# Pooling, attention and routed experts in one kernel: 64x64 tiles on TensorE, a four-step pipeline and a new order of work

## The diff under test

Scores and context become products of 64x64 tiles, four places of the array in turn, and G a product over 64 rows each; the copy of x that context reads is transposed into the same PSUM bank as G and evacuated with it, so VectorE's copies and the loads by DMA of the block tiles go. Scores, exponential and normalisation work in one tile in place, and context of step k runs three steps after its scores. The window scores of four pairs go to four groups of 32 columns, in three groups of 8, 8 and 16 pairs instead of four of 8; the weights stay fp32 in the first 8 of 16 rounds, and in the last 8 they are written to a DRAM scratch and read back over the partitions, after which POOL adds the two halves of each window and VectorE sums the rest. The experts' outputs are laid out with the expert innermost, the hidden layer is one fp32 product over 64 rows, tiles follow the batch halves so that no DMA gathers them, the first experts' tile begins before the last attention steps are done, and each tile is stored by ten transfers on SyncE's queue instead of two on POOL's.

The core of the diff:

```diff
+    GROUPS = [(0, 2), (8, 2), (16, 4)]
...
+        ROUNDS = {2: [8], 3: [9, 10], 4: [11], 5: [12], 6: [13], 7: [14], 8: [15]}
+        MEAN_AT = {0: 1, 5: 2, 9: 3, 12: 4, 14: 5}
+        VAR_AT = {1: 1, 5: 2, 9: 3, 12: 4, 14: 5}
...
+            def store_weights():
+                sp.wait_ge(s_wprob, 3)
+                for tile in range(4):
+                    sp.dma_start(wrows[:, tile, :, :].rearrange("s b t -> s b t"),
+                                 wexp[32 * tile:32 * tile + 8, 2, :]).then_inc(s_wrows, 16)
+            def spread_by_dma(n):
+                i = n - EARLY
+                _, _, s, tile = place(n, 0)
+                if i == 0:
+                    sp.wait_ge(s_wrows, 64)
+                after(sp, s_prodp, n - NWB + 1 if i >= NWB else 0)
                 for b2 in range(2):
+                    sp.dma_start(wb[i % NWB][b2 * F:b2 * F + F, :, :],
+                                 wrows[s, tile:tile + 2, b2, :].unsqueeze(0).to_broadcast([F, 2, T])).then_inc(s_wb[i % NWB], 16)
...
+            def store(t):
+                q, b2 = t // 2, t % 2
+                src, at = osb[t % 2], s_out[t % 2]
+                rows = o[b2, q * QP:(q + 1) * QP]
...
+                sp.wait_ge(s_fin, t + 1)
+                part(0, 0, 2 * NW)
+                part(0, 2 * NW, P)
+                part(1, P, 3 * NW)
+                part(1, 3 * NW, 5 * NW)
+                part(1, 5 * NW, 2 * P)
+                part(2, 2 * P, 6 * NW)
+                part(2, 6 * NW, FT)
...
+            def product(n):
+                after(pool, s_pool, n - 1)
+                if n >= EARLY:
+                    i = n - EARLY
+                    pool.wait_ge(s_wb[i % NWB], 32 * (i // NWB + 1))
+                    link(pool, pool.tensor_tensor(prod[:, n % 2, :, :], x_sb[:, 2 * n:2 * n + 2, :], wb[i % NWB][:, :, :], ALU.mult), s_prodp, n + 1)
+                    v = prod[:, n % 2, :, :].rearrange("p j (w k) -> p (j w) k", k=WIN)
+                    pool.tensor_tensor(v[:, :, 0:WIN // 2], v[:, :, 0:WIN // 2], v[:, :, WIN // 2:WIN], ALU.add).then_inc(s_fold, 1)
+                    return
                 pool.wait_ge(s_wcp, n + 1)
+                pool.tensor_tensor(prod[:, n % 2, 1, :], x_sb[:, place(n, 1)[0], :], wbc[:, n % 2, :], ALU.mult).then_inc(s_prodp, 1)
+            def normalise(k):
...
+            def evac_g(k):
+                after(act, s_c, k - 3)
                 for a in range(2):
                     act.wait_ge(s_g, k * 2 + (a + 1))
-                    nc.scalar.copy(G[s][:, 2 * a:2 * a + 2, :].rearrange("p c n -> p (c n)"), psG[:, a, 0:2 * G4]).then_inc(s_gev, 1)
+                    nc.scalar.copy(GX[k % 4][:, a * GX_COLS:(a + 1) * GX_COLS], psG[:, a, 0:GX_COLS]).then_inc(s_gev, 1)
...
+            def window_sum(n):
+                if n < EARLY:
                     dve.wait_ge(s_prod, n + 1)
+                    dve.wait_ge(s_prodp, n + 1)
+                    part = WIN
+                else:
+                    dve.wait_ge(s_fold, n - EARLY + 1)
+                    part = WIN // 2
+                nc.vector.tensor_reduce(hT[:, 2 * n:2 * n + 2, :], prod[:, n % 2].rearrange("p j (w k) -> p j w k", k=WIN)[:, :, :, 0:part],
                                         AX.X, ALU.add).then_inc(s_pool, 1)
...
-            def max_sub(k, s):
-                for a in range(2):
-                    dve.wait_ge(s_s, k * 2 + (a + 1))
-                    nc.vector.tensor_reduce(rmax[:, 8 * a:8 * a + 8], sS[:, a], AX.X, ALU.max).then_inc(s_max, 1)
-                    if a == 0:
-                        after(dve, s_c, k - 1)
-                    nc.vector.tensor_copy(XB[s][:, a, :], psS[:, a, 384:512]).then_inc(s_xb, 1)
-                after(dve, s_exp, k)
-                for a in range(2):
-                    dve.wait_ge(s_max, k * 2 + (a + 1))
-                    nc.vector.tensor_tensor(D[:, 8 * a:8 * a + 8, :], sS[:, a],
-                                            rmax[:, 8 * a:8 * a + 8].unsqueeze(2).to_broadcast([P, 8, NW]),
-                                            ALU.subtract).then_inc(s_sub, 1)
-                dve.wait_ge(s_xtr, k + 1)
-                nc.vector.tensor_copy(XB[s][:, 2:4, :], psC[:, :, 384:512]).then_inc(s_xb, 1)
...
+            def max_sub(k):
+                dve.wait_ge(s_s, k * 2 + 2)
+                sS = psS.rearrange("p h (g u) -> p h g u", u=NW)
+                link(dve, nc.vector.tensor_reduce(rmax[:, :].rearrange("p (h g) -> p h g", h=2), sS, AX.X, ALU.max), s_max, k + 1)
+                after(dve, s_t, 2 * (k - 3))
+                nc.vector.tensor_tensor(Ex[k % 4][:, :, :, :, 0:NW].rearrange("p h g c u -> p h (g c) u"), sS,
+                                        rmax[:, :].rearrange("p (h g) -> p h g", h=2).unsqueeze(3).to_broadcast([P, 2, 8, NW]),
+                                        ALU.subtract).then_inc(s_sub, 1)
...
                 link(dve, nc.vector.tensor_tensor(gate[:, :, :], lmask[:, :, :], wide(lrec[:, :]), ALU.mult), s_gate, n)
                 for j in range(3):
-                    dve.wait_ge(s_y, k * 3 + (j + 1))
-                    link(dve, nc.vector.tensor_tensor(z[:, j % 2, :, :], psY[j].rearrange("p (e c) -> p e c", e=E),
-                                                 gate[:, j, :].unsqueeze(2).to_broadcast([P, E, F]), ALU.mult),
-                         s_z, k * 3 + (j + 1))
-                    nc.vector.tensor_reduce(ysel[:, j, :], z[:, j % 2, :, :].rearrange("p e c -> p c e"), AX.X,
-                                            ALU.add).then_inc(s_ys, 1)
+                    dve.wait_ge(s_y, t * 3 + (j + 1))
+                    link(dve, nc.vector.tensor_tensor(z[:, j % 2, :, :], psY[j].rearrange("p (c e) -> p c e", e=E),
+                                                      gate[:, j, :].unsqueeze(1).to_broadcast([P, F, E]), ALU.mult),
+                         s_z, t * 3 + (j + 1))
+                    nc.vector.tensor_reduce(ysel[:, j, :], z[:, j % 2, :, :], AX.X, ALU.add).then_inc(s_ys, 1)
+                    if t == 0 and j == 0:
+                        residual(NSTEP - 1)
...
+            def score(g, s):
+                base, slots = GROUPS[g]
+                if g == 2 and s == 0:
+                    pe.wait_ge(s_wsub, 1)
+                pe.wait_ge(s_x[base // CHUNK + s], 16)
+                for j in range(4):
+                    last = mm(psScore[g][32 * j:32 * j + 32, :], wscore[:, s * 32:s * 32 + 32],
+                              x_sb[:, base + 4 * s + j, :], start=(s == 0), stop=(s == slots - 1))
+                if s == slots - 1:
                     last.then_inc(s_score, 1)
...
+            def spread_weights(n, j):
+                pair, g, s, tile = place(n, j)
+                lo = 32 * tile
+                mm(psW(n, j), sel[lo:lo + 32, s, :], wexp[lo:lo + 32, g, :], start=True, stop=True).then_inc(s_wbc, 1)
+            def early_round(n):
+                pe.wait_ge(s_wprob, place(n, 0)[1] + 1)
+                after(pe, s_prod, n - 1)
+                after(pe, s_wcp, n - 1)
+                spread_weights(n, 0)
+                spread_weights(n, 1)
...
-            def scores(k, s):
-                pe.wait_ge(s_gev, k * 2 + 2)
-                pe.wait_ge(s_xt[s], (k - s) * 32 + 64)
-                if isinstance(k, int) and k == 0:
-                    pe.wait_ge(s_wsub, NQ)
-                after(pe, s_sub, k * 2)
-                after(pe, s_xb, k * 3)
-                after(pe, s_res, k - 2)
-                for b in range(4):
-                    mm(psS[:, b // 2, (b % 2) * G4:(b % 2 + 1) * G4], XT[s][:, b, :],
-                       G[s][:, :, b * NW:(b + 1) * NW], start=True, stop=True)
-                    if b % 2 == 1:
-                        nc.tensor.transpose(psS[:, b // 2, 384:512], XT[s][:, b // 2, :], ident[:, :]).then_inc(s_s, 1)
...
+            def flip_x(k):
+                q, r0 = k // QS, 2 * (k % QS)
+                if k % QS == 0:
+                    pe.wait_ge(s_xn, q + 1)
+                    pe.wait_ge(s_swap[q], 32)
+                after(pe, s_gev, 2 * k)
+                for r in range(2):
+                    nc.tensor.transpose(psG[:, r, GW:GX_COLS],
+                                        XQ[:, q, r0 + r, :, :].rearrange("p s t -> p (s t)"), ident[:, :])
+            def make_g(k):
+                q, r0 = k // QS, 2 * (k % QS)
+                for c2 in range(2):
+                    for a in range(2):
+                        c = 2 * a + c2
+                        last = mm(psG[:, a, c2 * G4:(c2 + 1) * G4], qk[a * F:a * F + F, c * P:(c + 1) * P],
+                                  XQ[a * F:a * F + F, q, r0:r0 + 2, :, 0:NW].rearrange("p r s t -> p (r s) t"), start=True, stop=True)
+                        if c2 == 1:
+                            last.then_inc(s_g, 1)
+            def scores(k):
+                q, r0 = k // QS, 2 * (k % QS)
+                pe.wait_ge(s_gev, 2 * k + 2)
+                after(pe, s_sub, k)
+                for b2 in range(2):
```

(283 more changed lines are left out.)

904 lines of the change are left out of this document (307 added, 597 removed).

## The program it belongs to

```python
# x: (64, 64, 375), padded in time to 376
xp = x.reshape(B, F, nw, 8).transpose(0, 2, 3, 1)
weights = softmax(einsum('bwkf,of->bwko', xp, w) + b, axis=2)
h = sum(xp * weights, axis=2)                       # (64, 47, 64)

n = layernorm(h)
q = einsum('btd,hrd->bhtr', n, Q)
k = einsum('bud,hrd->bhur', n, K)
attn = softmax(einsum('bhtr,bhur->bhtu', q, k) / sqrt(64))
ctx = einsum('bhtu,bud->bhtd', attn, n)
h = h + einsum('bhtd,hde->bte', ctx, VO)

H = gelu(layernorm(h) @ W1 + b1)                    # exact gelu, HID = 256
probs = softmax(H @ Wg + bg)
assign = argmax(probs)
for e in range(8):
    out += where(assign == e, probs[:, e:e+1] * (H @ Wd[e] + bd[e]), 0)
return h + out
```

## Baseline

| | |
|---|---|
| time, median of 3 runs | 227.76 us (227.61 to 228.16) |
| time of the profiled execution | 229.09 us |
| its span in the profile | 227.3 us, 4342 instructions |
| TensorE matmul (PE), busy | 202.9 us, 89% of the span |
| TensorE weight load (PEld) | 160.4 us, 71% |
| VectorE (DVE) | 181.3 us, 80% |
| ScalarE (ACT) | 118.2 us, 52% |
| POOL | 93.7 us, 41% |
| chain that ended last | DVE 37%, PE 36%, issue 13%, ACT 7% |

### Its profile

One profiled execution on the slowest core, in us unless ns is written; L12 is line 12 of the kernel. 1 busy time (PEld: TensorE's weight loads), 2 busy tenths in 40 slices (PEclk: granted clock), 3 DMA queues, 4 the chain that ended last, 5 costly groups with the idle time before them and its releaser, 6 DMA issues.

```text
span 227.3 us, 4342 instructions
## 1 busy us (share of the span) xinstructions
PE 202.9 (89%) x1304; PEld 160.4 (71%) x1304; DVE 181.3 (80%) x392; ACT 118.2 (52%) x192; POOL 93.7 (41%) x91
## 2 busy tenths in 40 slices
PE   7898995867889998999989989896999999999890
PEld 4354643756688888988878878785877887777660
DVE  4356879979778979799798877966389999989985
ACT  2001133336558575675746747468867558555800
POOL 7503305564847522775024435343232534253520
PEclk9999998579999999999999999999999999999998
DMA  4999401111011111111111111320112122311000
GB/s 117 345 378 342 79 0 35 34 34 30 4 32 34 36 26 26 30 30 34 25 28 26 30 32 28 65 46 1 25 29 60 34 49 61 68 34 34 20 17 17
DMA packets 41212, 13.51 MB, mean 59 GB/s; under 512 B 36753, under 2 KB 40977, under 8 KB 41197
## 3 DMA queue, kind: packets, MB, share of 16 engines
q1 hardware_dynamic: 39213, 12.32, 22.8%
q0 software_dynamic: 448, 0.67, 0.9%
q10 hardware_dynamic: 1536, 0.33, 0.7%
HBM read 7.15 MB, written 0.77 MB: 35 GB/s over the span
## 4 chain that ended last, share of the span: by engine, by line
DVE 37%; PE 36%; issue 13%; ACT 7%; DMA 2%; POOL 2%; DVEq 1%; SPq 1%; ACTq 0%; POOLq 0%
DVE x_sb L824 7%; PE bank L939 6%; DVE ysel L827 6%; PE bank L856 5%; PE bank L906 5%; PE bank L951 4%; DVE rmax L708 3%; PE bank L925 3%; PE bank L892 3%; DMA x_sb<-in_x_dram 2%; PE bank L884 2%; PE bank L879 2%; DVE rsum L723 2%; DVE xn_fine L700 2%; POOL Pn L406 2%
## 5 line engine op out<-in xcount | busy, mean ns | idle before, releaser
L406 POOL TENSOR_TENSOR Pn<-Ex,rrec 128x752 f32<-128x752 f32 x16 | 23.3, 1457 | 45.5 <-DVE rrec L725 37.9
L400 POOL TENSOR_TENSOR prod<-x_sb,wbc 128x752 f32<-128x752 f32 (+1 forms) x16 | 25.3, 1584 | 36.8 <-ACT wbc L502 35.1
L906 PE MATMUL bank<-G,XT 128*128 128x188 f32 x128 | 27.9, 349 | 2.5 <-DVE XB L719 1.8
L906 PEld LDWEIGHTS bank<-G,XT 128*128 128x128 f32 x128 | 22.5, 205 | 6.0 <-issue 2.5
L827 DVE TENSOR_REDUCE ysel<-x_sb 128x64 f32<-128x512 f32 x24 | 25.4, 1058 | 0.8
L939 PE MATMUL bank<-PT,XB 128*128 128x188 f32 x128 | 24.6, 335 | 0.3
L519 ACT COPY G<-bank 128x376 f32<-128x376 f32 x32 | 14.3, 472 | 20.2 <-PE bank L892 20.2
L467 POOL TENSOR_TENSOR h_fine<-Hs,h_coarse 128x752 fp32r<-128x752 f32 x8 | 14.3, 1783 | 22.5 <-ACT h_coarse L548 18.6
L1039 PE MATMUL bank<-wd_coarse,h_coarse 128*128 128x512 f32 x48 | 22.5, 470 | 0.7 <-POOL h_fine L467 0.7
L856 PE MATMUL bank<-x_sb,wscore 128*96 128x376 f32 x64 | 21.5, 481 | 0.9 <-DMA x_sb<-in_x_dram 0.9
L939 PEld LDWEIGHTS bank<-PT,XB 128*128 128x128 f32 x128 | 20.0, 189 | 2.3 <-issue 0.5
(11 more groups left out here) (121 smaller groups left out, 455.0 us busy)
## 6 DMA issues: line engine op xcount, KB each, us to landing
x_sb<-in_x_dram SPq DMA_DIRECT2D x8, 750.0 KB, 11.2
XT<-xnT SPq DMA_DIRECT2D x64, 23.5 KB, 1.9
XG<-xn_coarse SPq DMA_DIRECT2D x32, 23.5 KB, 1.9
XG<-xn_fine SPq DMA_DIRECT2D x32, 23.5 KB, 1.9
xq<-xn_coarse SPq DMA_DIRECT2D x16, 47.0 KB, 2.1
xq<-xn_fine SPq DMA_DIRECT2D x16, 47.0 KB, 2.1
hq<-hT SPq DMA_DIRECT2D x16, 47.0 KB, 2.1
wd_sb<-in_L_ffn_Wd_dram SPq DMA_DIRECT2D x2, 256.0 KB, 7.4
```

Of the source, the lines that this page charges most:

```text
L400: pool.tensor_tensor(prod[:, s, direct:2, :], x_sb[:, at(n * 2 + direct, 2 - direct), :], wbc[:, s, direct:2, :], ALU.mult).then_inc(s_pro ...
L406: pool.tensor_tensor(Pn[s][:, :, 0:NW], Ex[:, :, :], rrec[s][:, :].unsqueeze(2).to_broadcast([P, 16, NW]), ALU.mult).then_inc(s_pn, 1)
L906: mm(psS[:, b // 2, (b % 2) * G4:(b % 2 + 1) * G4], XT[s][:, b, :], G[s][:, :, b * NW:(b + 1) * NW], start=True, stop=True)
```

## Forecast, written ahead of the run

The prediction took TensorE to set the pace of the attention stretch, with the new steps bound by several engines. Its terms: 227.8 - 27 - 12 - 3 - 1 + 5 = 190 us, range 179 to 206.

## Measured

The edit saved 10.4% of the run time.

The kernel takes 204.92 us (median of 10 runs, 203.51 to 207.95), against 227.9 us before: a ratio of 0.896 (95% interval 0.892 to 0.900). That is 23 us faster where 38 us were forecast, inside the range and near its upper end. Medians are those of all runs, while ratios and intervals leave out runs more than 1.5% above the fastest of their kernel.

What follows compares the result with a forecast made beforehand.

Steps and rivals of the forecast that it cites:

- Steps of 5.0 us, 27 us less: Attention steps: each falls from 6.7 to an estimated 5.0 us, 16 x 1.7 = 27 us less.
- Scores and context were put at 1.0 to 1.5 us: Attention steps on TensorE: with both splits into 64x64 tiles, these matmuls fall from 3.0 us to 1.0 to 1.5 us.
- G and fewer transposes: Attention steps on TensorE: the unsplit G product and fewer transposes give about another 1 us.
- bound by several engines at once: Attention steps: the estimated step of 5.0 us is limited by several engines together.
- First scores 12 us earlier: Head: fewer score matmuls, no three-way split and half the pooling deferred bring the first subtraction, at 46.47 us, about 12 us forward.
- Drain of the attention and earlier first experts' tile, 3 us less: Attention's end: the four-step drain and the earlier first expert tile together give perhaps 3 us.
- Experts 1 us less: Experts: TensorE has no idle time, 10.00 of 10 us, so VectorE's contiguous reduction saves about 1 us in all.
- Tail 5 us longer: Last store: ten transfers instead of two, at 0.60 us an issue, lengthen the tail by 5 us.
- The way to end slower: Attention steps: small matmuls do not overlap, scores and context take 6.0 us, 48 us more, ending near 245 us; slower: 0.07.

## Review

### Why the direction was right and the size too large

The change makes the kernel 23 us faster (227.9 to 204.9 us), and the main cause is the attention stretch: its 15 intervals from step to step fall from 104.4 to 79.6 us, 24.8 us less in the profiles. The head gives another 9.5 us, and what follows the attention takes 8.7 us back. TensorE set the pace of a step before (14.38 of 15 us busy) and does so after (14.57 of 15), and what it has to do in the stretch became shorter, from 95.7 to 70.7 us. The largest part of that are the 64x64 products of scores and context, which run in four places of the array at a time: 2.8 us of matmul a step became 1.45 us. With nothing changed but the order of these products, each place finishing before the next, the span rose by 16.6 us to 218.2 us in one run; that order leaves some overlap, so overlap is worth rather more than that. (It also lets consecutive products write the same bank of PSUM, which no run separates.)

The overlap is not the only source. With that order scores and context take 2.7 us a step, about as long as in the kernel before, and the stretch is still 12.8 us shorter (91.6 us). TensorE's chain shows where some of that comes from: the products that spread the weights, 0.33 us each time, have left the steps, and the transposes of x take 0.22 us instead of 0.44. No run takes this half apart. With VectorE's copies put back as 13.5 us of dead work the span rose by only 4.5 us, so VectorE's relief of these copies is the smaller part. The Trainium skill, "TensorEngine Tiling (Array Packing)", section "Key Properties", says that different tiles can load weights and multiply in parallel; the trace agrees, with 0.040 us a record where the untiled product took 0.16 us.

The prediction's points:

- Steps of 5.0 us, 27 us less: nearly right, 24.8 us, with some luck. Scores and context were put at 1.0 to 1.5 us and take 1.45 us. G and fewer transposes were to give another 1 us and give about 0.25: G takes 0.84 us where it took 0.87, and the transposes of x half of 0.44. The weights' products, which the term left out, made up for part of it. Steps were to be bound by several engines at once; the late ones are bound by TensorE alone. Twelve of 15 intervals average 4.7 us, better than forecast, but three take 7.3 to 8.1 us: waits for window sums, for a swap by DMA, and for weights whose read stood behind a waiting swap in SyncE's queue. With that read issued first, the last of them fell from 7.7 to 4.5 us and the span by 2.8 us.
- First scores 12 us earlier: 9.5 us, a size that was off. No run takes this stretch apart; it bundles the scoring, the weights without a split and the deferred pooling. The chain that ended last stands on the load of x until 23.6 us, where in the kernel before it left the load at 7.6 us.
- Drain of the attention and earlier first experts' tile, 3 us less: wrong, 1.7 us more between the last subtraction and the first experts' product. The expert block's early products were placed in TensorE's queue ahead of the attention's last ones, and one of them waited for ScalarE's table load of 1.28 us and a gelu. Moving one product back gave 1.4 us; the rest of the miss no run explains.
- Experts 1 us less: wrong, 3.5 us more. The step that failed is reading the stretch by TensorE's busy time in 10 us of it: that TensorE had no idle time there says nothing of new work and new waits. The early start moved the last projection of the attention and two late layer norms into the stretch, so TensorE has 2.3 us more to do there at full clock (59.3 us against 57.0). The two layer norms are scaled behind the mix of a tile, and the hidden layer of a later tile waits for them; moving the scaling ahead of the mix took the experts from 64.4 to 60.75 us, at a granted clock of 1.00 instead of 0.97. Some 1.6 us of that are the clock: in two runs that edited only work of the attention stretch (the copies put back, the pooling weights' read issued first) the clock stayed at 1.00 in this stretch, and it took 62.8 us. The shorter reduction (1.06 to 0.69 us each) did not shorten a tile (7.3 to 7.5 us before, 7.4 after, TensorE busy throughout), but VectorE now ends 1.4 us behind the last experts' product instead of 3.2, more than the 1 us forecast.
- Tail 5 us longer: 3.5 us. The ten transfers are there, but one is issued every 0.37 us, not every 0.60 us as read from a load at the start; the two stores that end the kernel before, on the same queue, took 0.43 and 0.45 us.
- The way to end slower, that the small products do not overlap, did not happen. Its price of 245 us does not follow from the prediction's terms: 48 us more for scores and context, with the 12, 3 and 1 us saved and the 5 us lost, is 265 us, or 249 with the 1 us a step for G and transposes.

The misses add up to some 12 us of the 38 us forecast: 2.2 in the steps, 2.5 in the head, 4.7 in the drain and 4.5 in the experts, less 1.5 in the tail. The two large ones lie where attention hands over to the experts, which the prediction took from busy shares without following each engine's queue.

### What to carry to other kernels

Where block-diagonal operands are half zeros and TensorE sets the pace, cut them into tiles and let consecutive products go to different places of the array; the order is part of the gain. When work of the next stage is begun early, follow each in-order queue: a product or a DMA that waits holds back everything placed behind it, and moving one line was worth 1.4 to 3.7 us here. Work that is moved forward does not vanish either: what it pushes back lengthens the stage behind it. A transfer that is ready should stand ahead of one that waits for a result.

### What the runs showed of the hardware

- The overlap depends on the order: 16 score records (8 products of two records) took 0.64 us when each product went to another place than the one before, about 0.9 us in pairs of one place; 32 context records took 0.81 us, and 1.7 to 1.8 us with four products in a row in one place. Products split only by rows (G, 64x128) took 0.105 us a record against 0.16 us untiled, a factor of 1.5.
- A stall of TensorE can be paid twice. After the wait at 147.5 to 148.2 us the granted clock was 0.66 from 148 to 152 us, and six experts' records took 2.72 us, mostly at half speed (the lower level, 1.2 instead of 2.4 GHz), where they take 1.4 to 1.6 us. A second wait of the same length, at 166.3 to 167.1 us, was not followed by a lower clock. With the pooling weights' read issued first, the lower clock came before the experts instead, behind a wait of 1.3 us (0.72 from 124 to 130 us), and the experts took 62.8 us without any other change to them; with the layer norms' scaling ahead of the mix the clock stayed at 1.00 in both places.
